# Graph attention: the odd head's probabilities transposed in 32x32 blocks by VectorE, the blocks placed by transfers through memory

### What is the reference?

```python
for l in range(2):
    q = ((x @ Wq[l].T + bq[l]) * scaling).reshape(n, 8, 64)
    k = (x @ Wk[l].T).reshape(n, 8, 64)
    v = (x @ Wv[l].T).reshape(n, 8, 64)
    scores = jnp.einsum('ehd,ehd->eh', q[tgt], k[srcidx])        # one score per edge and head
    m = jax.ops.segment_max(scores, tgt, num_segments=n)
    p = jnp.exp(scores - m[tgt])
    s = jax.ops.segment_sum(p, tgt, num_segments=n)
    w = p / (s[tgt] + 1e-16)
    agg = jax.ops.segment_sum(w[:, :, None] * v[srcidx], tgt, num_segments=n)
    attn = agg.reshape(n, 512) @ Wo[l].T + bo[l]
    x = batchnorm(x + attn, g1[l], beta1[l])
    ff = relu(x @ W1[l].T + b1[l]) @ W2[l].T + b2[l]
    x = batchnorm(x + ff, g2[l], beta2[l])
```

### Which lines change?

For odd units below 56 of each layer (28 of 64), TensorE's transposes and the copy from PSUM are left out. In their place VectorE transposes the 128x1024 probabilities in 32x32 blocks within each band of 32 partitions, SBUF to SBUF (`FL`, two buffers); one transfer stores `FL` to a buffer in memory and four transfers, one for each band of 32 partitions of the target, read it back into `PTr`, 1 KB pieces. `PTr`'s columns are laid out as (8 blocks of 32 targets, source block, 32 targets), so `agg` reads 32-element runs, eight of them. The remaining even units' copies from PSUM all go to ScalarE, instead of VectorE; the last eight units stay divided between the two. In the order, most `agg` jobs come one pair of units later, and query and key projections, the sums' broadcast and two weight loads are moved. The store of a unit's blocks is issued on the SP queue ahead of the read-back of the unit before.

```diff
--- before.py
+++ after.py
@@ -55,28 +55,35 @@
     return n // 16, n % 2, n % 16 // 2
 
 
+FLIPS = [n for n in range(UNITS - 8) if n % 2 == 1]
+FLIP_BUFFERS = 2
+FLIPS_BEFORE = {n: i for i, n in enumerate(FLIPS)}
+
+
 def attention_order():
 
     order = [("q", 0), ("q", 1), ("k", 0), ("k", 1)]
     for n in range(0, UNITS + LAG + 4, 2):
         m = n - LAG
         if 0 <= m < UNITS:
-            order += [("turn", m), ("turn", m + 1)]
+            order += [("flip" if i in FLIPS_BEFORE else "turn", i) for i in (m, m + 1)]
         if n < UNITS:
             order += [("score", n), ("score", n + 1)]
-        if m >= 16 and m % 16 == 2:
+        if m >= 16 and m % 16 == 4 or m == UNITS + 2:
             order.append(("rsum_bc", m // 16 - 1))
-        if n % 8 == 2 and 8 <= n < UNITS - 8:
+        if n % 8 == 4 and 8 <= n < UNITS - 8:
             order.append(("q", n // 8 + 1))
         if n == 4:
             order.append(("k", 2))
-        if n % 16 == 6 and n < UNITS - 16:
-            order.append(("k", 2 * (n // 16) + 3))
-        if n % 16 == 14 and n < UNITS - 32:
-            order.append(("k", 2 * (n // 16) + 4))
+        if n == 8:
+            order.append(("k", 3))
+        if n % 8 == 0 and 16 <= n < UNITS - 16:
+            order.append(("k", n // 8 + 2))
         if m >= 16 and m % 16 == 0:
             order.append(("rsum", m // 16 - 1))
-        if m >= 4 and m % 4 == 0:
+        if m >= 6 and m % 4 == 2 and m < UNITS - 4:
+            order.append(("agg", m // 4 - 1))
+        if m in (UNITS - 4, UNITS):
             order.append(("agg", m // 4 - 1))
     return order
 
@@ -148,7 +155,9 @@
         if l:
             add(f"gv{l}", 4, [V, A])
         for step, i in attention_order():
-            engine = {"q": V, "k": V, "score": V, "turn": (V, A)[i % 2], "rsum": V, "rsum_bc": V, "agg": A}[step]
+            if step == "flip":
+                continue
+            engine = {"q": V, "k": V, "score": V, "turn": A if i < UNITS - 8 else (V, A)[i % 2], "rsum": V, "rsum_bc": V, "agg": A}[step]
             jobs.append(((f"{step}{l}g", i), engine))
         add(f"wo{l}", FC, [V])
         add(f"h{l}", 2, [A])
@@ -258,6 +267,8 @@
         tiny = sb("tiny", [P, 4])
         bns = sb("bns", [P, 8])
 
+        FL = sb("FL", [P, FLIP_BUFFERS, N])
+
         psum = ctx.enter_context(nc.psum_tensor("slots", [P, 4, N], fp32))
 
 
@@ -360,7 +371,7 @@
         Q1R, Q1L = split_at("Q1R", pt_at + 4 * 4096, [P, FC, N]), split_at("Q1L", pt_at, [P, FC, N])
         QT1 = PT[:, 0:4096].rearrange("p (c n) -> p c n", c=FC)
 
-        PTr = PT[:, 0:8192].rearrange("p (b e s n) -> p b e s n", b=2, e=2, s=TT)
+        PTr = PT[:, 0:8192].rearrange("p (b e u s q) -> p b e u s q", b=2, e=2, u=8, s=TT)
         SMs = [SM[:, 0, :], SM[:, 1, :], PT[:, 8192:9216], PT[:, 9216:10240]]
         GV = XN
         rT = nc.alloc_sbuf_tensor_at("rT", [64, P], fp32r, offset=ones_at)
@@ -413,6 +424,7 @@
             sem(n) for n in ("state_moved", "state_rounded", "state_rest", "state_whole", "x_back", "gv1_loaded"))
         agg_rounded, agg_rest, last_agg_rounded, last_agg_rest = (
             sem(n) for n in ("agg_rounded", "agg_rest", "last_agg_rounded", "last_agg_rest"))
+        flipped, blocks_out, blocks_moved = sem("flipped"), [sem(f"blocks_out{r}") for r in range(FLIP_BUFFERS)], [sem(f"blocks_moved{r}") for r in range(4)]
         neg_dst_made, distances_made, dst_rows_ready = sem("neg_dst_made"), sem("distances_made"), sem("dst_rows_ready")
         wqn_loaded, wkn_loaded, bias_rows_loaded, wcol_made, ucol_made = (
             sem(n) for n in ("wqn_loaded", "wkn_loaded", "bias_rows_loaded", "wcol_made", "ucol_made"))
@@ -487,7 +499,7 @@
             n = ROWS.index(name)
             eng.wait_ge(row_loaded[n % 2], 16 * (n // 2 + 1))
 
-        def turned(eng, copy_out, l, n):
+        def pt_free(eng, l, n):
 
             g = n // 4
             if g >= 2:
@@ -495,8 +507,19 @@
             else:
 
                 eng.wait_ge(psum_full, INDEX[("mixout1", 3) if l == 0 else ("gv1", 3)] + 1)
-            copy_out(PTr[:, g % 2, n % 2, :, n // 2 % 2 * P:(n // 2 % 2 + 1) * P], f"turn{l}g", n,
-                     lambda s: s.rearrange("p (s n) -> p s n", s=TT))
+
+        def moved(wait, l, n):
+
+            i = len(FLIPS) * l + FLIPS_BEFORE[n]
+            wait(blocks_moved[i % 4], 16 * 4 * (i // 4 + 1))
+
+        def turned(eng, copy_out, l, n):
+
+            g = n // 4
+            pt_free(eng, l, n)
+            half = n // 2 % 2 * 4
+            copy_out(PTr[:, g % 2, n % 2, half:half + 4, :, :].rearrange("p b s q -> p s b q"), f"turn{l}g", n,
+                     lambda s: s.rearrange("p (s b q) -> p s b q", s=TT, b=4))
 
         LAST_USE = {
             "wqT": ("M", 1), "wkT": ("score0", TT - 1), "winT": ("attn0", TT - 1), "win": ("xmT", 0),
@@ -554,12 +577,39 @@
                 sp.dma_start(spill_v[:, 2 * j:2 * j + 2, :], X[:, 2 * j:2 * j + 2, :]).then_inc(x_spilled, 16)
             sp.wait_ge(x_spilled, 16 * 4)
             sp.dma_start(SXR[:].bitcast(fp32), XTR[:].bitcast(fp32)).then_inc(state_moved, 16)
-            load_weight("w120")
-            load_weight("go0")
-            sp.wait_ge(psum_full, INDEX[("agg0g", UNITS // 4 - 1)] + 1)
-            sp.dma_start(gv1_whole, a["gv1"].rearrange("(k p) n -> p k n", p=P)).then_inc(gv1_loaded, 16)
-            for name in ("gq1", "gk1", "w121", "go1"):
-                load_weight(name)
+
+            def blocks_away(l, n):
+                i = len(FLIPS) * l + FLIPS_BEFORE[n]
+                sp.wait_ge(flipped, i + 1)
+                if i >= 4:
+                    sp.wait_ge(blocks_moved[i % 4], 16 * 4 * (i // 4))
+                sp.dma_start(a["blocks"][i % 4], FL[:, i % FLIP_BUFFERS, :]).then_inc(blocks_out[i % FLIP_BUFFERS], 16)
+
+            def blocks_back(l, n):
+                i = len(FLIPS) * l + FLIPS_BEFORE[n]
+                half = n // 2 % 2 * 4
+                sp.wait_ge(blocks_out[i % FLIP_BUFFERS], 16 * (i // FLIP_BUFFERS + 1))
+                pt_free(sp, l, n)
+                for j in range(4):
+                    sp.dma_start(PTr[32 * j:32 * j + 32, n // 4 % 2, n % 2, half:half + 4, :, :].rearrange("p b s q -> p b (s q)"),
+                                 a["blocks"][i % 4, :, 256 * j:256 * j + 256].rearrange("(b r) x -> r b x", b=4)
+                                 ).then_inc(blocks_moved[i % 4], 16)
+
+            for l in range(L):
+                if l:
+                    sp.wait_ge(psum_full, INDEX[("agg0g", UNITS // 4 - 1)] + 1)
+                    sp.dma_start(gv1_whole, a["gv1"].rearrange("(k p) n -> p k n", p=P)).then_inc(gv1_loaded, 16)
+                    for name in ("gq1", "gk1"):
+                        load_weight(name)
+                for n in FLIPS:
+                    blocks_away(l, n)
+                    if n != FLIPS[0]:
+                        blocks_back(l, FLIPS[FLIPS_BEFORE[n] - 1])
+                    if n == 45:
+                        load_weight(f"w12{l}")
+                    if n == 49:
+                        load_weight(f"go{l}")
+                blocks_back(l, FLIPS[-1])
 
             sp.wait_ge(psum_full, INDEX[(f"rsum_bc{L - 1}g", H // 2 - 1)] + 1)
             load_row(2)
@@ -970,7 +1020,7 @@
                         exp_unit(taken[0])
                         taken[0] += 1
 
-                pt_free = (psum_full, INDEX[("mixout1", 3) if l == 0 else ("agg0g", UNITS // 4 - 1)] + 1)
+                second_keys_free = (psum_full, INDEX[("mixout1", 3) if l == 0 else ("agg0g", UNITS // 4 - 1)] + 1)
                 taken = [0]
                 for step, n in attention_order():
                     if step == "q":
@@ -984,16 +1034,16 @@
                         if pair >= 2:
                             act.wait_ge(psum_full, INDEX[(f"score{l}g", 16 * pair - 17)] + 1)
                         elif pair == 1:
-                            act.wait_ge(*pt_free)
+                            act.wait_ge(*second_keys_free)
                         src = full(act, f"k{l}g", n)
                         nc.scalar.activation(KS[pair % 2][:, 0, hs], src[:, 0:D], ACT.Copy).then_inc(k_rounded, 1)
                     elif step == "score" and n >= 1:
                         exp_until(n - 1)
-                        if n == 55:
+                        if n == 59:
                             round_weight(6 + 3 * l)
                     elif step == "turn":
                         exp_until(n)
-                        if n % 2 == 1:
+                        if JOBS[INDEX[(f"turn{l}g", n)]][1] == "act":
                             turned(act, copy_out, l, n)
                     elif step == "agg":
                         if l == 0:
@@ -1513,7 +1563,9 @@
                                                 ALU.subtract).then_inc(dve_evacuated, 1)
                     elif step == "score":
                         src = full(dve, f"score{l}g", n)
-                        if n >= SMB:
```

(25 more changed lines are left out.)

### What does the profiler show before the change?

One profiled execution on the slowest core, in us unless ns is written; L12 is line 12 of the kernel. 1 busy time (PEld: TensorE's weight loads), 2 busy tenths in 40 slices (PEclk: granted clock), 3 DMA queues, 4 the chain that ended last, 5 costly groups with the idle time before them and its releaser, 6 DMA issues.

```text
span 1086.0 us, 15726 instructions
## 1 busy us (share of the span) xinstructions
PE 1011.1 (93%) x5787; PEld 721.4 (66%) x5794; DVE 632.7 (58%) x1087; ACT 493.8 (45%) x766; POOL 246.3 (23%) x137
## 2 busy tenths in 40 slices
PE   6999999999989999999999999989899999999925
PEld 2836556888777868777777776734777777767413
DVE  4785576468693245265656663643556566654495
ACT  1674434555524124065555663122555555651144
POOL 2000000899630513200000073011000000470400
PEclk9999999999999999999999999999999999999977
DMA  9101100002000311400001010210000001100202
GB/s 330 49 0 39 40 9 12 1 1 78 1 1 1 116 39 40 155 1 2 1 1 40 1 40 1 77 39 0 1 2 1 1 1 40 40 1 20 80 1 77
DMA packets 18528, 37.43 MB, mean 34 GB/s; under 512 B 3804, under 2 KB 5020, under 8 KB 17950
## 3 DMA queue, kind: packets, MB, share of 16 engines
q1 hardware_dynamic: 15134, 34.37, 9.2%
q10 hardware_dynamic: 3328, 2.15, 0.6%
HBM read 30.22 MB, written 4.19 MB: 32 GB/s over the span
## 4 chain that ended last, share of the span: by engine, by line
PE 75%; DVE 8%; POOL 7%; issue 6%; ACT 3%; DMA 1%; DVEq 0%; SPq 0%; ACTq 0%; POOLq 0%
PE slots L1726 62%; PE slots L1793 12%; POOL MASK L646 2%; POOL MASK L640 1%; POOL KR L645 1%; DMA W<-in_wkT 1%; POOL X L677 1%; POOL PT L637 1%; DVE XT L1464 1%; DVE PT L1522 1%; ACT X L1050 1%; DVE Q1L L1452 0%; DVE X L1610 0%; DVE XT L1485 0%; POOL WL L657 0%
## 5 line engine op out<-in xcount | busy, mean ns | idle before, releaser
L1121 DVE COPY PT<-slots 128x1024 f32<-128x1024 f32 (+1 forms) x65 | 78.9, 1214 | 71.5 <-PE slots L1793 70.4
L1726 PE MATMUL slots<-PT,XN 128*64 128x256 f32 x1024 | 117.6, 382 | 0.0
L1726 PE MATMUL slots<-KS,QS 64*128 64x512 f32 x768 | 105.6, 406 | 7.5 <-DVE KS L1512 3.1
L701 POOL TENSOR_TENSOR QS<-QF,QS 128x512 fp32r<-128x512 f32 x16 | 20.7, 1291 | 357.0 <-PE slots L1793 327.5
L745 ACT ACTIVATE PT<-slots 128x1024 f32<-128x1024 f32 x68 | 69.7, 1024 | 67.3 <-PE slots L1793 62.4
L1726 PEld LDWEIGHTS slots<-PT,XN 128*64 128x64 f32 x1024 | 70.6, 137 | 42.0 <-issue 8.9
L1522 DVE CUSTOM_DVE_ANT_0 PT<-slots,MASK 128x1024 f32<-128x1024 f32 x64 | 75.8, 1222 | 31.7 <-PE slots L1726 31.7
L1522 DVE CUSTOM_DVE_ANT_0 SM<-slots,MASK 128x1024 f32<-128x1024 f32 x64 | 75.8, 1222 | 29.8 <-PE slots L1726 29.8
L1726 PEld LDWEIGHTS slots<-KS,QS 64*128 64x128 f32 x768 | 69.7, 184 | 28.1 <-issue 6.7
L965 ACT ACTIVATE SM<-SM,nm 128x1024 f32<-128x1024 f32 x64 | 73.2, 1144 | 25.2 <-DVE nm L1522 25.2
L965 ACT ACTIVATE PT<-PT,nm 128x1024 f32<-128x1024 f32 x64 | 73.3, 1146 | 19.4 <-DVE nm L1522 19.4
(11 more groups left out here) (394 smaller groups left out, 2101.9 us busy)
## 6 DMA issues: line engine op xcount, KB each, us to landing
X<-in_x SPq DMA_DIRECT2D x4, 512.0 KB, 11.5
W<-in_wout SPq DMA_DIRECT2D x2, 1024.0 KB, 6.3
W<-in_gq SPq DMA_DIRECT2D x2, 1024.0 KB, 5.1
W<-in_gk SPq DMA_DIRECT2D x2, 1024.0 KB, 5.2
spill<-X SPq DMA_DIRECT2D x4, 512.0 KB, 2.6
SXR<-XTR SPq DMA_DIRECT2D x1, 2048.0 KB, 8.4
W<-in_w SPq DMA_DIRECT2D x2, 1024.0 KB, 4.9
W<-in_go SPq DMA_DIRECT2D x2, 1024.0 KB, 5.3
```

The lines of the kernel that those rows point to most:

```text
L701: nc.gpsimd.tensor_tensor(QS[:, j % 2, 1, :], QF[:], QS[:, j % 2, 0, :].bitcast(fp32), ALU.subtract).then_inc(q_split, 1)
L1121: nc.vector.tensor_copy(dst, src).then_inc(dve_evacuated, 1)
L1726: return nc.tensor.matmul(o_, lhsT, rhs, start=start, stop=stop)
```

### How fast was the old version?

| | |
|---|---|
| time, median of 3 | 1087.02 us (1084.65 to 1087.87) |
| the profiled execution's own time | 1087.95 us |
| its span in the trace | 1086.0 us |
| TensorE busy, matmuls | 1011.1 us (93%) |
| VectorE / ScalarE / GpSimd busy | 632.7 / 493.8 / 246.3 us |
| DMA, all queues | 37.43 MB, mean 34 GB/s |
| chain that ended last | PE 75%, DVE 8%, POOL 7% |

### Faster or slower?

The edit saved 3.7% of the run time.

The changed kernel takes 1046.28 us (1044.79 to 1047.82) against 1087.44 us for the kernel before in the same series: ratio 0.9628, 95% interval 0.9611 to 0.9645. The profiled executions' spans are 1043.8 and 1086.0 us, 42.2 us apart.

A forecast was written before the change was run, and what follows sets the result against it. The prediction took TensorE, busy throughout the attention stage, to set the pace. From 1087 us it took off 51 us of transposes and added 4 us of waits, giving 1040 us, range 1031 to 1068.

The forecast's parts named there:

- 56 odd units times 0.91 us of TensorE's transposes, 51 us removed: Attention, both layers: one unit's eight transposes cost 0.91 us on the path; removing 56 units' transposes saves 51 us.
- A block transpose takes as long as the copy from PSUM: VectorE in attention: two block transposes replace two 1.22 us copies, load unchanged at 8.2 us in an 11.5 us cycle.
- The blocks go out to memory and back in time, with about 2 us to spare: Attention transfers: out plus back some 6 us against about 11.5 us before aggregation, queue order taking 5.8 us of it.
- 4 us in all for waits at the layers' ends and beside weight loads: Allowance of 4 us added for waits at ends of layers and where weight loads share the transfers' queue.
- The aggregation slowed by reading 32-element runs: Possible loss in attention's aggregation: 10% of 118 us, leaving the kernel at 1052 us; no chance of its own given.
- The strongest way to the other side, block transposes at half speed or a queue that piles up: Rival in attention: 28 aggregations each wait 2.5 us or more, 70 us against 51, kernel near 1105 us; slower overall 0.09.

### Why the prediction held, and which terms were mis-sized

The forecast was 1040 us, in a range from 1031 to 1068, and the kernel took 1046.28. The main cause is what was forecast. In the attention stage TensorE was busy all the time, and eight 128x128 transposes per odd unit left it: the time for two pairs of units went from 13.40 to 11.65 us, all of it in the transposes, and TensorE's busy time fell by 48.3 us. With the same number of transposes given back to TensorE, and everything else of the change left in place, the kernel took 1084.6 us against 1085.7 before (ratio 0.9994, 0.9982 to 1.0006), so the other parts of the change come to nothing in sum. They are not all nothing by themselves: the new order alone made the kernel 0.38% slower (1089.9 us), which the moved copies, the block transposes in place of copies and the fewer PSUM slots must make good.

Point by point:

- *56 odd units times 0.91 us of TensorE's transposes, 51 us removed.* Right in mechanism, slightly large. The eight transposes that stay take 0.88 or 1.02 us, and those that went 0.875 (1.75 us for two units), so 49.0 us; TensorE's busy time shows 48.3.
- *A block transpose takes as long as the copy from PSUM.* It took 1.24 us against 1.22. VectorE's total stayed at 632 us, and it did not become the limit.
- *The blocks go out to memory and back in time, with about 2 us to spare.* Right in the middle of a layer, though the working doesn't give it as it stands: 6 us for out and back and 5.8 us for the queue's order are more than the 11.5 us set against them. There is room only because the store, which landed after 3.2 us, runs within those 5.8 us; that the 2 us came out so near is luck. From 540 to 580 us the four read-backs that complete a group are issued by 560.24 us, 3.4 us more bring them to about 563.6, and the aggregation starts at 565.46, 1.8 us later. Size hardly set the time to landing: 3.4 us for 128 KB read back and 3.2 us for 512 KB stored (medians). The Trainium skill, "DMA: Bandwidth & Descriptors", in the section "Anatomy of one DMA — SWDGE (gpsimd) path", gives a fixed cost of about 2.0 us for a transfer issued from GpSimd. These come from another queue, so the figure can't be checked here; the quickest read-back took 2.7 us.
- *4 us in all for waits at the layers' ends and beside weight loads.* This term was too small. It was an allowance with no row behind it, and it didn't hold the second of two causes. Waits for moved blocks came to 4.1 us, at the first group of each layer and where a 1 MB weight load is issued between the block transfers (at 595.86 us, landing after 7.3 us and not 5). Leaving all transfers out gave 1041.3 us, and its two layers were 4.4 us shorter, so they cost about 4 us, and the traces show nothing else that they slow. What the term lacked is GpSimd's part: the new order puts its last subtraction of each layer (2.35 us) on top of a VectorE operation on 128x16 elements, which TensorE waits for. That operation took 2.29 and 2.16 us instead of 0.17, TensorE waited 4.3 us for it, and after the pause its next matmuls ran at about 0.6 of full clock. The kernel with the new order alone has this collision too. With one more edit to the changed kernel, ScalarE's rounding of the output weight moved one pair of units ahead, the collision was gone and the kernel took 1042.7 us.
- *The aggregation slowed by reading 32-element runs.* It did not happen: 117.6 us before and after.
- *The strongest way to the other side, block transposes at half speed or a queue that piles up.* Neither occurred. Block transposes ran at the copy's speed, and from 540 to 580 us the DMA engines were busy 0.55 of the time, with no wait of TensorE for them.

In the traces TensorE's busy time fell by 48.3 us and its idle time rose by 6.1, which makes the 42.2 us between the spans; the times measured differ by 41.2 (1087.44 - 1046.28). The forecast of 1040 us had removed 51 and given back 4: it was 2 to 3 us too high on the first term and 2 us too low on the second, and the last 1.5 us are the difference between single executions and medians.

### To carry to other kernels

Where one engine is busy all the time, count only what leaves it, read from the chain of waits; then look for what the shorter stage pulls together. Jobs moved within a stage bring operations of other engines side by side that had some microseconds between them, and a tiny operation on the critical path is the one to check. A full transpose can be split into 32x32 blocks on VectorE and a placement by transfers, as long as the consumer is scheduled later than the round trip. Here it took 5.7 us from the issue of one unit's store to the landing of the read-backs queued behind it (476.91 to 482.57 us). Those read-backs are the odd unit's before it, whose own store went out a pair of units earlier: they were in place 9.1 us after their block transpose had ended (473.45 us).

### What did the runs show of the hardware?

- VectorE's 128x16 operation with both inputs in SBUF, issued 0.08 us after a GpSimd subtraction on SBUF had begun, took 2.29 us and ended 0.02 us after it; 0.17 us with GpSimd idle. The Trainium skill, "SBUF — State Buffer", section "Who interferes with whom", says that a VectorE instruction with two SBUF inputs contends with a GpSimd instruction that reads SBUF; it calls the contention an exclusive lock and says that the order of issue decides who blocks. The traces agree in all eight such meetings (two layers of four kernels, 1.94 to 2.31 us), and in the run with the rounding moved, where the two lie apart and the operation took 0.17 us.
- 58.7 MB more traffic through SBUF and memory (37.43 to 96.14 MB) left the length of matmuls and copies unchanged between the kernels before and after, and that of block transposes between the changed kernel and the one without the transfers.
- A pause of TensorE at the end of a layer was mostly followed by a lower granted clock. In the changed kernel, after 4 us with 1.12 us of work, it averaged 0.62 over the next 4 us (between its levels of 1.2 and 2.4 GHz), with 12 matmuls; with ScalarE's rounding moved, after 2.75 us of work in 4, it was 1.00, with 24. Of the eight layer ends at which TensorE waited about 2 us for the collision (two layers of the changed kernel and of those with the transposes given back, the new order alone and no transfers), seven had a fall (to a mean of 0.50 to 0.73 over 4 us); of the four without that wait (the kernel before and the one with the rounding moved), one had (0.75). What else decides it stays open.
